# A gated cross-attention block with a quantized feed-forward: maxima before the last stores and V, another order in the projection's head, halves in the up stage

## The edit

It has three parts, and some edits that they need.

1. *Row maxima.* SyncE leaves the projection without waiting for the last stores and for group 0's stacks; these two semaphores now live past the stage. In attention TensorE waits for the stacks alone before the maxima of group 0, and for V after `PREPARE`; SyncE waits for all stores before it loads group 1. The V tiles of the last chunk are stored by ScalarE, each right behind the evacuation of the next one, and no longer by SyncE.
2. *The projection's head.* VectorE does the key weights' low part first, then one of the mask operations, then chunk 0's context; the rest of the mask's rows, the query and output weights' low parts and the scaling of the bias rows move behind or into chunk 0, which is written out by hand (`head=True`) with two low parts of turned x ahead of the keys. ScalarE moves the high parts of the last two weights and the tanh of the gates into chunk 0 and runs one square root early. `row_keep` lies in another place. Chunk 1 is outside the loop now, and the loop covers batches 1 and 2.
3. *Up.* The first four units are split: their first halves ("A") are made between the turns of tiles 4 to 7, their second halves ("B") after them. The first runs of VectorE are short: four of two half units, two of one unit, one of two, then runs of four as before; 24 runs instead of 19. The two rows of scale and shift are computed right behind the reciprocal, and the last three parameter operations wait once.

```diff
         def chunks(eng, chunk):
-            with eng.Fori(0, B - 1) as b:
+            chunk(0, 1, False)
+            with eng.Fori(1, B - 1) as b:
...
             load_stacks(sp, d, k, k.qs0, k.ks0, 0, group_loaded)
-            store(B - 1, 1)
-            for s in range(2):
-                sp.wait_ge(stored[s], 16 * STORES * (B + 1))
-            sp.wait_ge(group_loaded, 16 * STACK_LOADS)
+            store(B - 1, 1, True)
...
+            def store_v(b, s, n, t):
+                act.wait_ge(evacuated, OUT * (n + 1) + 5 + t)
+                act.dma_start(d["V"].rearrange("(b g) p k e -> b k p g e", g=GH)[b][4 * s + t],
+                              vf[:, s, t].rearrange("p (g e) -> p g e", g=GH)).then_inc(stored[s], 16)
...
                 for e in range(4):
+                    if head and e == 3:
+                        deviation(0)
...
                     nc.scalar.activation(vf[:, s, t], pj[(4 + t) % RING][:], ACT.Copy, scale=1 / W_UP).then_inc(evacuated, 1)
+                    if last and t > 0:
+                        store_v(b, s, n, t - 1)
                     if t == 0:
                         high(0)
                     if t < 3:
                         high(t + 1)
+                    if head and t == 0:
+                        high_weight(2)
+                    if head and t == 3:
+                        high_weight(3)
+                if head:
+                    act.wait_ge(gate_in, 32)
+                    nc.scalar.activation(k.gate[:], gate[:], ACT.Tanh).then_inc(gate_ready, 1)
+                if last:
+                    store_v(b, s, n, 3)
...
+            act.wait_ge(consts_done, 1)
+            nc.scalar.activation(spare[:], k.eps[:], ACT.Sqrt)
             high_weight(1)
             act.wait_ge(cols_in, 32)
-            deviation(0)
-            high_weight(2)
-            high_weight(3)
+            chunk(0, 0, False, True)
             chunks(act, chunk)
...
+                if head:
+                    low(0)
+                    low(1)
+                    keys(0)
+                    low_weight(2)
+                    low(2)
+                    low(3)
+                    for e in range(1, 4):
+                        keys(e)
+                    low_weight(3)
+                else:
...
             load(0, 0)
+            for s in range(2):
+                sp.wait_ge(k.parts_stored[s], k.all_parts)
             load(1, 1)
...
-            pe.wait_ge(loaded[0], 16 * LOADS)
+            pe.wait_ge(k.group0_loaded, 16 * STACK_LOADS)
...
+            pe.wait_ge(loaded[0], 16 * LOADS)
             steps(pe, body)
...
-        FLOW = [("T", i) for i in range(PER)]
+        SPLIT = 4
+        FLOW = [("T", i) for i in range(PER // 2)]
+        for u in range(SPLIT):
+            FLOW += [("A", u), ("T", PER // 2 + u)]
         for u in range(UNITS):
-            FLOW.append(("H", u))
+            FLOW.append(("B" if u < SPLIT else "H", u))
...
-        RUNS = [(u, 4) for u in range(0, STORED, 4)] + [(u, 2) for u in range(STORED, UNITS - 2, 2)] + [(UNITS - 2, 1), (UNITS - 1, 1)]
+        RUNS = [(SPLIT, 1), (SPLIT + 1, 1), (SPLIT + 2, 2)] + [(u, 4) for u in range(SPLIT + 4, STORED, 4)] + [(u, 2) for u in range(STORED, UNITS - 2, 2)] + [(UNITS - 2, 1), (UNITS - 1, 1)]
+        HALVES = [(half, first, 2) for half in "AB" for first in range(0, SPLIT, 2)]
...
         chain(nc.vector.reciprocal(self.inv, self.scale))
+        inverse_ready()
```

More of the change, by code:

```diff
@@ L103, in stage_project @@
         km_ready, k_hi, k_lo, q_hi, q_lo = sem("k_kept_ready"), sem("k_hi_ready"), sem("k_lo_ready"), sem("q_hi_ready"), sem("q_lo_ready")
[L104 to L105 removed]
+        stored, group_loaded = k.parts_stored, k.group0_loaded
         w_in = [sem(f"weight_loaded{i}") for i in range(4)]
@@ L137, in load, with store @@
                 sp.dma_start(w_raw[:, s] if s == 0 else w_raw[:, s].rearrange("p (c e) -> p c e", e=D), ffn_piece(d, b, s)).then_inc(w_loaded[s], 16)
-            def store(b, s):
+            def store(b, s, last=False):
                 n = 2 * b + s
@@ L145, in store @@
                 sp.dma_start(groups("KL")[:, :, cols], kl[:, s]).then_inc(stored[s], 16)
-                hold(sp, evacuated, OUT * (n + 1) + 8, sp_passed)
-                for t in range(4):
-                    sp.dma_start(d["V"].rearrange("(b g) p k e -> b k p g e", g=GH)[b][4 * s + t],
-                                 vf[:, s, t].rearrange("p (g e) -> p g e", g=GH)).then_inc(stored[s], 16)
+                if not last:
+                    hold(sp, evacuated, OUT * (n + 1) + 8, sp_passed)
+                    for t in range(4):
+                        sp.dma_start(d["V"].rearrange("(b g) p k e -> b k p g e", g=GH)[b][4 * s + t],
+                                     vf[:, s, t].rearrange("p (g e) -> p g e", g=GH)).then_inc(stored[s], 16)
                 hold(sp, q_lo, 4 * (n + 2), sp_passed)
@@ L388, in layer_norm, with chunk @@
                                             ALU.subtract, ALU.mult).then_inc(xn_ready, 1)
-            def chunk(b, s, last):
+            def chunk(b, s, last, head=False):
                 n = 2 * b + s
@@ L394, in chunk, with keys @@
                 dve.wait_ge(stored[s], 16 * STORES * (b + 1))
-                for e in range(4):
+                def keys(e):
                     dve.wait_ge(evacuated, OUT * (n + 1) + e + 1)
@@ L1171, in _ @@
                 nc.vector.tensor_scalar(xq[:, i % NQ], xs[:, i], -MAGIC, par.lo, ALU.add, ALU.max).then_inc(first_quantized, 1)
-            for r, (first, n) in enumerate(RUNS):
-                dve.wait_ge(gelu_done, first + n)
+            for r, (half, first, n) in enumerate(HALVES):
+                dve.wait_ge(gelu_done, done(half, first + n - 1))
+                run = g[:, first:first + n, 0:HALF] if half == "A" else g[:, first:first + n, HALF:S]
+                nc.vector.tensor_reduce(k.toph[:, r, 0:1], run, AX.XY, ALU.max)
+                nc.vector.tensor_reduce(k.toph[:, r, 1:2], run, AX.XY, ALU.min, negate=True).then_inc(top_step, 1)
+            for r, (first, n) in enumerate(RUNS, len(HALVES)):
+                dve.wait_ge(gelu_done, done("H", first + n - 1))
                 run = g[:, first % NG:first % NG + n] if first < STORED else k.kept[:, first - STORED:first - STORED + n]
@@ L1184, in _ @@
                     before, j = FLOW[n - RING]
-                    pe.wait_ge(copied if before == "T" else gelu_done, j + 1)
+                    if before == "T":
+                        pe.wait_ge(copied, j + 1)
+                    else:
+                        pe.wait_ge(gelu_done, done(before, j))
                 out = ring[n % RING]
@@ L1197, in _ @@
                 if m == 0:
-                    pe.wait_ge(copied, PER * (tc + 1))
-                for j in range(2):
+                    pe.wait_ge(copied, PER // 2 if kind == "A" else PER * (tc + 1))
+                for j in {"A": (0,), "B": (1,), "H": (0, 1)}[kind]:
                     for c in range(DC):
@@ L1233, in _ @@
                     continue
-                if i % 2 == 0:
+                if i % 2 == 0 and kind != "A":
                     take_off(PER + i // 2)
-                act.wait_ge(multiplied, i + 1)
+                act.wait_ge(multiplied, done(kind, i))
                 if NG <= i < STORED:
@@ L1450, in build @@
                 k.extra = si("minus_max_cols", [P, KT, GH * XR], F16)
+                k.parts_stored = [inner.enter_context(nc.semaphore(f"parts_stored{i}")) for i in range(2)]
+                k.group0_loaded = inner.enter_context(nc.semaphore("group0_loaded"))
                 stage_project(nc, d, k)
```

71 lines of the change are left out of this document (40 added, 31 removed).

## What the kernel has to compute

```python
x = x + tanh(g_xattn) * xattn(layernorm(x), ctx, mask)     # B=4, S=1024, D=512, H=16, head size 32
x = x + tanh(g_ffn) * ffn(layernorm(x))                    # hidden 2048
# xattn: Q from x, K and V from ctx (each with bias), scores/sqrt(32), mask == 0 -> -1e9,
#        softmax, times V, output projection with bias
# ffn:   qlinear(gelu(qlinear(h, W1, b1)), W2, b2)
# qlinear: activations quantized to 8 bits with ONE scale and zero point from the min and max of
#          the whole tensor, weights symmetric with one scale, product of the integers, rescaled
```

## Where the time went without the edit

| | |
|---|---|
| runs | 1560.24 us median of 3 (1559.3 to 1560.6) |
| profiled execution, its own time | 1566.79 us |
| its span | 1565.0 us |
| busy: PE, DVE, ACT, POOL | 1401.6 (90%), 1261.4 (81%), 895.1 (57%), 917.1 (59%) us |
| granted TensorE clock, mean | 0.967 of full speed |
| row maxima, VectorE line 814 | 512 of 1214 ns |
| pair sums, GpSimd line 725 | 512 of 1327 ns |
| exponentials, ScalarE line 779 | 512 of 1024 ns |

### Profiler output for the unedited kernel

The page is one execution under the profiler, slowest core; times in us unless marked ns, Lnnn a source line. Parts: engine busy times, 40 slices in busy tenths (PEclk is TensorE's granted clock), DMA queues, the critical chain, the costliest instruction groups (busy, mean ns, idle before and its releaser), DMA issues. The chain is left out here.

```text
span 1565.0 us, 34332 instructions
## 1 busy us (share of the span) xinstructions
PE 1401.6 (90%) x14598; PEld 579.0 (37%) x14598; DVE 1261.4 (81%) x1271; ACT 895.1 (57%) x1043; POOL 917.1 (59%) x697
## 2 busy tenths in 40 slices
PE   2899999849999999999999999999989859984997
PEld 1344444313333333333333333333334324431443
DVE  7777677468888888888888888888738859998776
ACT  3233333207676766766777666676773867862453
POOL 7223211027888888888888888888874579900000
PEclk9899999979999999999999999999999969996999
DMA  9366565571331333123331333030028515644885
GB/s 296 100 221 211 194 194 168 136 192 44 89 99 58 78 88 82 49 53 86 82 68 33 86 85 83 28 74 22 16 75 295 189 81 242 252 178 178 285 305 199
DMA packets 126923, 207.10 MB, mean 132 GB/s; under 512 B 11956, under 2 KB 65204, under 8 KB 125248
## 3 DMA queue, kind: packets, MB, share of 16 engines
q1 hardware_dynamic: 119616, 187.73, 38.7%
q0 software_dynamic: 3424, 8.95, 1.8%
q10 hardware_dynamic: 3744, 8.39, 1.6%
HBM read 124.29 MB, written 72.35 MB: 126 GB/s over the span
## 5 line engine op out<-in xcount | busy, mean ns | idle before, releaser
L725 POOL TENSOR_TENSOR x<-x 128x512 f32<-128x512 f32 x512 | 672.8, 1327 | 143.3 <-ACT x L779 136.6
L814 DVE TENSOR_REDUCE row_max<-ring 128x1 f32<-128x1024 f32 x512 | 610.1, 1214 | 103.3 <-PE ring L625 101.1
L779 ACT ACTIVATE x<-ring 128x1024 f32<-128x1024 f32 x512 | 514.1, 1024 | 235.3 <-PE ring L687 234.3
L649 PE MATMUL o_acc<-x,v 128*32 128x512 f32 x2048 | 264.1, 592 | 3.2 <-ACT x L779 2.3
L687 PE MATMUL ring<-ffn_w_int 128*32 128x512 f16 x2560 | 194.0, 380 | 6.0 <-DVE row_max L814 6.0
L625 PE MATMUL ring<-ffn_w_int 128*32 128x512 f16 x2560 | 193.7, 379 | 6.1 <-DVE row_max L814 6.1
L625 PE MATMUL ring<-x 128*32 128x512 f16 x1536 | 119.0, 391 | 28.6 <-DMA v<-scratch_V 16.8
L658 PE MATMUL sum_acc<-x,ones 128*32 128x512 f32 x1024 | 132.1, 592 | 1.6 <-POOL x L725 1.6
L1410 PE MATMUL down<-ffn_w_int,hq 128*128 128x512 bf16 x512 | 115.2, 386 | 18.7 <-ACT hq L1396 18.7
L1201 PE MATMUL hid<-xqT,ffn_w_int 128*128 128x512 bf16 x512 | 121.5, 394 | 8.3 <-ACT xqT L1231 7.6
L687 PEld LDWEIGHTS ring<-ffn_w_int 128*32 128x32 f16 x2560 | 63.1, 96 | 152.3 <-DVE row_max L814 79.2
(11 more groups left out here) (203 smaller groups left out, 2039.6 us busy)
## 6 DMA issues: line engine op xcount, KB each, us to landing
scratch_G<-gelu SPq DMA_DIRECT2D x56, 512.0 KB, 2.6
g_in<-scratch_G SPq DMA_DIRECT2D x28, 1024.0 KB, 6.4
x<-in_ctxT SPq DMA_DIRECT2D x8, 1024.0 KB, 7.0
x<-in_x SPq DMA_DIRECT2D x8, 1024.0 KB, 9.0
scratch_V<-x SPq DMA_DIRECT2D x32, 256.0 KB, 3.1
v<-scratch_V SPq DMA_DIRECT2D x16, 512.0 KB, 8.6
out<-x POOLq DMA_DIRECT2D x7, 1024.0 KB, 7.5
ffn_w_int<-scratch_QH SPq DMA_DIRECT2D x20, 256.0 KB, 4.1
```

Source lines behind the costliest of these rows:

```text
L649: last = nc.tensor.matmul(oacc[h * DK:(h + 1) * DK], v[buf][:, kt, h * DK:(h + 1) * DK], prob[:, s % 2, h, part], tile_position=(0, h * DK ...
L725: nc.gpsimd.tensor_tensor(pair[:, s % 2, h], prob[:, s % 2, h, 0], prob[:, s % 2, h, 1], ALU.add).then_inc(pair_done, 1)
L779: nc.scalar.activation(prob[:, s % 2, h], ring[slot][:], ACT.Exp, scale=SM_SCALE).then_inc(exp_done, 1)
L814: nc.vector.tensor_reduce(mraw[:, i:i + 1], ring[slot][:], AX.XY, ALU.max).then_inc(max_done, 1)
```

## Timing with the edit

Faster: a run takes 2.3% less time than it did.

The changed kernel takes 1524.58 us (median of 4, 1523.75 to 1525.41), the kernel before, run beside it, 1560.35 (1559.3 to 1560.6): 0.9771 of it, 95% interval 0.9756 to 0.9787, so 35.8 us less. The forecast was 1522.0, 38.2 less. The profiled execution took 1523.75 (span 1522.0). A second profile of each kernel is among the experiments, and sizes are taken from both.

What follows compares the result with a forecast made beforehand. The projection was taken as TensorE-bound (33.2 us a chunk), up as VectorE-bound, with idle time to gain at head, gap and up. 18.2 + 12.1 + 7.9 = 38.2 us off the 1560.2 median gave 1522.0, range 1516 to 1534 (8 in 10).

Steps and rivals of the forecast that it cites:

- The head: Projection's start: chunk 1 starts at 52.8 instead of 72.94, less a 1.9 us stall in it, gaining 18.2 us.
- The start at 15.1: Projection's head: TensorE's first product starts at 15.1 instead of 28.52, once `ctxT_lo` is done; 17.7 if behind a memset.
- The low-clock start: Chunk 0: TensorE's first 10 products run at low clock for 3.8 us, losing 1.6 us.
- The stall for the mask: Chunk 0: turns of normalized x wait for the mask, landing at 27.6, and normalization until 30.5; stall 0.9 us.
- those by VectorE: TensorE waits for VectorE's late low parts: 2.0 us ahead of chunk 0's Q products, 1.9 us in chunk 1.
- The second stall: Chunk 1: first `xnT_lo` done at 71.9, while TensorE wants it 18 us into the chunk, at 70; stall 1.9 us.
- The gap: Between projection and attention: the maxima's first product starts at 310.0 instead of 322.1, gaining 12.1 us.
- the second rival: Gap: V's 1 MB shares the engines with the stacks, which land late; 12.1 shrinks to 7, total 1527; chance 0.12.
- Up: Up stage: unit 11's gelu is done at 1294.3, the other 56 units end at 1415.8; gain 7.9 us, bounds 5 and 9.
- (1): Rival, head: VectorE cannot follow, stalls long enough to drop the clock; gain 10 instead of 18.2, total 1530; chance 0.2.
- (3): Rival, gap: the maxima do not start sooner, as leaving the stage waits for something as late; gain 0, 1534; chance 0.05.
- (4): Rival, slower: the head's lag does not fade, TensorE stalls in each chunk; 1564 at 6 us a chunk; chance 0.03.

Runs made afterwards that it cites:

- gap undone: The changed kernel with the end of the projection as before (SyncE stores V, waits for all stores and stacks; maxima wait for V): 1537.72 us (0.9844 of before).
- the later split: The changed kernel with GpSimd's first context split (chunk 1's) held until VectorE has done three keys of chunk 0: 1527.47 us (0.9783 of before).
- head undone: The changed kernel with the projection's head in the order of before, gap and up as changed: 1542.77 us (0.9870 of before).
- up undone: The changed kernel with the up stage and scale coefficients as before, last three parameters still changed: 1531.79 us (0.9803 of before).
- V on SyncE: The changed kernel with V's last four stores issued by SyncE again, between KL and QH, waits as changed: 1527.86 us (0.9782 of before).
- the run that also had its data earlier: The changed kernel with first mask and chunk 1's context loaded before query and output weights, first split held until chunk 0 is normalized: 1521.98 us (0.9738 of before).

## Review

### Why the prediction was right

**The sum.** 18.2 + 12.1 + 7.9 was forecast; the profiles show 18.2, 12.2 and 7.2. The medians differ by 35.8 and 37.6 in two measurements. That the head agrees to a tenth is luck: its end varies by 2 to 3 us from profile to profile (303.08 to 304.97 with before's head, 283.91 to 286.83 with the changed one), and terms of it missed in both directions.

**The head.** The start at 15.1 was right to 0.1 in both profiles: `ctxT_lo` took 2.29 across a memset, as the row of `w_lo` had said. (With the gap undone it was 16.98, as the first context landed 1.9 us later.) Chunk 1 was put at 52.8 and came at 51.86 to 53.31; its terms differ by run. The low-clock start was sized 1.6 and cost 14 products at 0.43 instead of 0.21 (3.0) in the first profile, 7 (1.5) in the second. The stall for the mask was put at 0.9 and was 0 and 1.11; those by VectorE at 2.0 and 1.9 and were 1.0 to 1.7 and 1.0 to 1.9. The reason given for the first of these, operations stretched beside GpSimd's split, is shown by the later split, where the query weights' low part is short. Two misses inside that term cancelled in part: the key's three operations took 3.5 and 4.2 us in the two profiles instead of 4.5, and the query weights' low part 3.24 instead of 2.3. It keeps 2.3 us beside a memset, which is what was read, but not beside the split. The second stall rests on a slip: 18 us after 52.8 is 70.8, not 70, and the stall would have been 1.1. The turn was in fact due 16.6 us into chunk 1 (69.44 - 1.00 - 51.86). What I had not seen: how far the split moves with the context's landing, which makes these terms ranges. Nor did I see that the start of before itself varies (28.52, 24.96), by whether two or three row operations fall into the fills.

**The gap.** 12.1 forecast; 13.1 between the first two profiles, 12.2 over all. SyncE's side was as described (last low part, QH, QL, out of the stage). V's issues on ScalarE did not delay the turned parts behind them. V's bytes did delay the stacks: two of the four stores landed only at 276.4 and 277.6, when the stacks had been asked for since 275.07. The stacks' last piece landed 3.5 to 3.8 us after the start of the projection's last product (the two profiles of the changed kernel, head undone, up undone), and 2.5 to 2.9 where SyncE stores V (the two of before, gap undone, V on SyncE). That is about 1.0 us, where the forecast added 0.5 and 0.8. It still put TensorE's start 1.0 us too late (5.0 after the last product's start; 4.05 measured), mostly by its base: it added 7.0 us to the end of the last issue, 301.69, while the last piece of before, issued at 301.27, had landed at 307.9. In the changed kernel the stacks and SyncE's way out now end within some tenths of each other: the profile names the stacks as the last in three of those four runs and the way out in the other, so neither alone would bring the maxima forward by much. This is where the page of the Trainium skill ("DMA: Bandwidth & Descriptors", Issuing engines are not separate DMA queues) spoke for the second rival. What it says of a second issuing engine, that it saves issue time alone, agrees with the 5.81 us on SyncE above; that the transfers interleave agrees with the later stacks, whose delay costs next to nothing here, as SyncE's way out ends as late.

**Up.** 7.9 forecast, 7.2 measured. The second halves start 18.17 us after `x_top` (1240.13), where 18.2 was worked out. Units 8 to 11 are ready 38.25 after it instead of 37.8, and the end comes 0.55 late, mostly by that. The scales ahead of the chain brought about 0.5, not 1.0 (the first turn starts 5.94 after `x_top` instead of 6.45), and the second halves still start when worked out.

**The rivals.** VectorE could follow (1), the stacks and V collided by about 1 us, not by the 5 that the rival needs (2), the maxima did start sooner (3), the lag did fade: TensorE is busy 231.22 of 232.5 us from chunk 1 on (4).

### What to carry to other kernels

When a stalled engine is to start sooner, move what it will wait for next as well: here an early start without the reordering kept 1.3 of 3.6 us in one run and some 3 of 7 to 10 in another. Taking an operation out of another one's way helps if the place that it moves to is free on both engines: holding the split back moved its price, and in the run that also had its data earlier most of the price went. And a single profiled execution can differ from the next by several us where a path begins at a DMA's landing, so take such terms as ranges, and use marks in several profiles to size a part.

### What the runs showed of the hardware

VectorE's TENSOR_SCALAR on the mask's rows did not run beside a GpSimd memset: 4x1024 elements took 0.7 to 1.0 us alone and 3.8 to 4.1 across memsets of 3.5 to 4.0 us. A reduction over as many elements took its 1.2 us beside a memset as well (in the changed kernel, where memsets run from 11.92 to 22.6):

```profile
14.80 1.20 DVE L463 TENSOR_REDUCE any_kept<-x 4x1 f32<-4x1024 f32 x1
```

`w_lo` and `ctxT_lo`, with two SBUF inputs, kept their 2.3 us beside memsets, and `w_lo` took 3.24 beside GpSimd's subtractions. By the first of these, 0.43 us between two landings of the mask (9.83 and 9.40) became 3.6 us at the first product. The Trainium skill ("SBUF — State Buffer", Who interferes with whom) states both: forms of VectorE that use both ports and any GpSimd operation exclude each other for a whole instruction, and two SBUF inputs meet only a GpSimd operation that reads SBUF. The rows agree; that the row operations used both ports, no row shows.

The time that an engine needs to issue a transfer is not fixed. Four V stores of 256 KB took 5.8 us to issue on SyncE, behind the stacks and two stores of K (which took 0.4 and 0.5), and landed a median of 7.6 us after their issue; on ScalarE they took 0.4 each and landed after 2.3 to 3.0. On SyncE alone, at the start of the changed kernel, the load of a 1 MB weight took 0.44 us to issue as the first and 6.71 as the sixth, with 5 MB asked for ahead of it. What is queued ahead is the likely reason; no run tests it by itself.
